# Gated cross attention with a quantised FFN: context taken in transposed, and the second down chunk made in halves

### What is the reference?

```python
# x (8, 256, 256), context ctx_1024 (8, 256, 256), 4 heads of 64
def _L0_xattn_ref(x, context, mask, Wq, Wkv, Wo):
    q = (x @ Wq).reshape(B, N, H, D).transpose(0, 2, 1, 3)
    kv = (context @ Wkv).reshape(B, M, 2, H, D).transpose(2, 0, 3, 1, 4)
    k, v = (kv[0], kv[1])
    attn = jnp.einsum('bhnd,bhmd->bhnm', q, k) * SCALE
    attn = jnp.where(mask[:, None, :, :], attn, -jnp.inf)
    attn = jax.nn.softmax(attn, axis=-1)
    out = jnp.einsum('bhnm,bhmd->bhnd', attn, v)
    out = out.transpose(0, 2, 1, 3).reshape(B, N, C)
    return out @ Wo

def _L0_ffn_ref(x, w_gate, w_up, w_down):      # w_gate, w_up (768, 256), w_down (256, 768)
    # act_qdq: round to 16 bits by the maximum of the whole tensor
    # lpbq_dequant: weights of 4 bits, one scale for each block of 32
    x = act_qdq(x)
    up = act_qdq(x @ lpbq_dequant(w_up).T)
    gate = act_qdq(x @ lpbq_dequant(w_gate).T)
    sig = fixed_qdq_u16(jax.nn.sigmoid(gate))
    gate = act_qdq(gate * sig)
    o = act_qdq(gate * up)
    return o @ lpbq_dequant(w_down).T

x = x + jnp.tanh(g_xattn[0]) * _L0_xattn_ref(_layernorm(x, axis=-1), ctx_1024, mask_BxSxS2_bf1, Wq, Wkv, Wo)
x = x + jnp.tanh(g_ffn[0]) * _L0_ffn_ref(_layernorm(x, axis=-1), w_gate, w_up, w_down)
```

### What does the change do?

The context comes into the kernel with its last two axes swapped, and the swap is made before the launch. ScalarE makes the high part of it straight from the loaded tile, GpSimd the low part (VectorE for batch 0). The context transposes are gone, and those of the input stand earlier in a step. GpSimd's weight passes, masks and the remainder of `wo` are put in another order. In the last step ScalarE takes the copy that VectorE had, weight copies and one normalisation are ScalarE's and come later, and PSUM banks are dealt out anew. The counts of warming matmuls change. In the down projection VectorE signs chunk 1 in two halves, ScalarE makes the high part of each, and the signs of chunk 2 stand ahead of the low part of chunk 1.

```diff
--- before.py
+++ after.py
...
 FIRST_C = 3
-HIGH_C = 2
+HIGH_C = 1
 OC = TT * P
...
 SIG_STEPS = 65536.0
-WARM_START, WARM_FIRST, WARM_XQ, WARM_GATE = 34, 8, 35, 16
+WARM_START, WARM_FIRST, WARM_LAST, WARM_XQ, WARM_GATE = 34, 8, 12, 24, 14
 BUSY_UP, BUSY_GATED, BUSY_PRODUCT, BUSY_TILE, BUSY_DOWN = 10, 8, 52, 9, 12
...
     out_view = out.rearrange("b (p t) d -> p b (t d)", t=TT)
-    ctx_view = ctx_in.rearrange("b (t p) d -> p b t d", p=P)
+    ctx_view = ctx_in.rearrange("b (c p) m -> p b c m", p=P)
     mask_view = mask.rearrange("b (p t) k -> p b (t k)", t=TT)
...
             u_scaled h_scaled u_sign_in uq_abs_done hq_done o_done o_scaled
-            oq_done x_done sign_done signed_done ol_done oh_half u_first_in oq_first oq_second signed_first oh_first ol_first x_first sign_first down_ready ys_done x_stored y_added0 y_added1 y_added2 y_added3 ys_last y_last scale_done""".split()
+            oq_done x_done sign_done signed_done ol_done oh_half u_first_in oq_first oq_second signed_first signed_one oh_first ol_first x_first sign_first down_ready ys_done x_stored y_added0 y_added1 y_added2 y_added3 ys_last y_last scale_done""".split()
         s = {n: sem(n) for n in names}
...
                 for b in range(2):
-                    at_least(sp, "tc_ready", 2 * i + b - 1)
-                    sp.dma_start(ctx_sb[b][:, :, :], ctx_view[:, bass.ds(2 * i + b, 1), :, :].rearrange("p o t d -> p (o t) d")) \
+                    at_least(sp, "ctxT_done", 2 * i + b - 1)
+                    sp.dma_start(ctx_sb[b][:, :, :], ctx_view[:, bass.ds(2 * i + b, 1), :, :].rearrange("p o c m -> p (o c) m")) \
                         .then_inc(ctx_in_done[b], 16)
...
 
+            def context_low(u):
+
+                pool.wait_ge(s["ctxT_hi"], u + 1)
+                pool.tensor_tensor(flat(ctxT[1]), flat(ctx_sb[u % 2]), flat(ctxT[0]).bitcast(f32), ALU.subtract).then_inc(s["ctxT_done"], 1)
+
             def mask_numbers(part):
...
             low_of("wkv_hi", 2, wkv_sb, wkv, slice(D, 2 * D), "wv_lo")
+            pool.wait_ge(s["wq_lo"], 1)
             mask_numbers(slice(0, 2))
             inverse_root(LN_PARTS[1], 2)
-            mask_numbers(slice(2, B))
-            low_of("wo_hi", 1, wo_sb, wo, slice(0, D), "wo_lo")
+            context_low(1)
             inverse_root(LN_PARTS[2], 3)
...
             divide(0)
+            low_of("wo_hi", 1, wo_sb, wo, slice(0, D), "wo_lo")
+            mask_numbers(slice(2, B))
+            context_low(2)
             divide(1)
...
                 if u < B:
+                    context_low(u)
+                if u == 5:
+                    weight_product(1)
+                if u == 6:
+                    weight_relative(0)
+                if u == 7:
+                    weight_high(1)
+                if u < B:
                     divide(u - 1)
...
                     weight_product(0)
-                    weight_product(1)
                 if u == 5:
                     weight_high(0)
-                    weight_relative(0)
                 if u == 6:
                     weight_low(0)
-                    weight_high(1)
                 if u == 7:
                     weight_relative(1)
+                if u == B:
                     weight_low(1)
...
 
+            def context_high(u):
+                act.wait_ge(ctx_in_done[u % 2], 16 * (u // 2 + 1))
+                act.activation(flat(ctxT[0]), flat(ctx_sb[u % 2]), ACT.Copy).then_inc(s["ctxT_hi"], 1)
+
             def step(u, first, project, score, attend, between=(), normalise=True):
...
                 if project:
-                    at_least(act, "tc_ready", u + 1)
-                    act.activation(flat(ctxT[0]), slot[1], ACT.Copy).then_inc(s["ctxT_hi"], 1)
+                    if u != 1:
+                        context_high(u)
                     for f in between[1:2]:
...
             step(0, 0, True, False, False, (lambda: high("wq", wq_sb, wq),))
+            context_high(1)
             high("wo", wo_sb, wo)
...
             last_probabilities(0, (0, 1))
-            weight_out(0, (0,))
             norm2(B - 1, 1)
-            last_probabilities(1, (0,))
+            last_probabilities(1, (0, 1))
             for qt in range(TT):
...
                 act.activation(last_values(0, qt), last_pv[qt][:, 0:CT * P].rearrange("p (c n) -> p c n", c=CT), ACT.Copy).then_inc(s["outT_hi"], 1)
+            weight_out(0, (0,))
+            norm2(B, 0)
             weight_out(0, (1,))
...
 
-                act.wait_ge(s["signed_done"], c + 1)
+                if c > 1:
+                    act.wait_ge(s["signed_done"], c + 1)
                 for tt in range(TT):
+                    if c == 1:
+                        act.wait_ge(s["signed_one"], tt + 1)
                     act.activation(o16[0][:, :, c * OC + tt * P:c * OC + (tt + 1) * P], o_sign[k][:, :, tt * P:(tt + 1) * P], ACT.Copy) \
...
             act.activation(y_scale[:, :], y_row[:, :], ACT.Identity, scale=SOT).then_inc(s["scale_done"], 1)
-            act.wait_ge(s["signed_done"], 1)
-            product_int(2, 0)
-
             for c in range(HIGH_C, B):
...
 
-            def keep_warm(n):
+            def keep_warm(n, dst=bank[4]):
 
                 for _ in range(n):
-                    pe.matmul(bank[4][:, 0:P], ident_bf[:, :], ident_bf[:, :], start=True, stop=True)
+                    pe.matmul(dst[:, 0:P], ident_bf[:, :], ident_bf[:, :], start=True, stop=True)
 
...
                     probabilities(1)
-                def context_transposes():
-
-                    pe.wait_ge(ctx_in_done[b], 16 * (i + 1))
-                    if isinstance(u, int) and u == 1:
-                        pe.wait_ge(s["kT_done"], 1)
-                    else:
-                        at_least(pe, "v_done", u)
+                def input_transposes():
+
+                    at_least(pe, "xn_ready", u + 1)
+                    if attend:
+                        at_least(pe, "x1_done", u - 1)
                     for ct in range(CT):
-                        for tt in range(KT):
-                            mm = pe.transpose(slot[1][:, ct * M + tt * P:ct * M + (tt + 1) * P], ctx_sb[b][:, tt, ct * P:(ct + 1) * P], ident[:, :])
-                    mm.then_inc(s["tc_ready"], 1)
-
-                if project and not (score and not attend):
-                    context_transposes()
+                        for tt in range(TT):
+                            mm = pe.transpose(slot[0][:, ct * S + tt * P:ct * S + (tt + 1) * P], xn[:, tt, ct * P:(ct + 1) * P], ident[:, :])
+                    mm.then_inc(s["tx_ready"], 1)
+
+                if project and attend:
+                    input_transposes()
                 if attend:
...
                     scores(0)
-                if score and not attend:
-                    context_transposes()
-                if project:
-                    at_least(pe, "xn_ready", u + 1)
-                    if attend:
-                        at_least(pe, "x1_done", u - 1)
-                    for ct in range(CT):
-                        for tt in range(TT):
-                            mm = pe.transpose(slot[0][:, ct * S + tt * P:ct * S + (tt + 1) * P], xn[:, tt, ct * P:(ct + 1) * P], ident[:, :])
-                    mm.then_inc(s["tx_ready"], 1)
+                if project and not attend:
+                    input_transposes()
                 if isinstance(u, int) and u == 0:
...
                     at_least(pe, "ctxT_done", u + 1)
+                    if isinstance(u, int) and u == 1:
+                        pe.wait_ge(s["kT_done"], 1)
+                    else:
+                        at_least(pe, "v_done", u)
                     if isinstance(u, int):
...
                     at_least(pe, "outT_done", u - 1)
+                    pe.wait_ge(s["wo_lo"], 1)
                     if not project:
...
             step(0, 1, True, True, False)
-            pe.wait_ge(s["wo_lo"], 1)
             with pe.Fori(1, B // 2) as i:
...
             def last_values(qt):
-                pe.wait_ge(s["ptA_done"], 3 * (B - 1) + qt + 2)
-                if qt == 1:
-                    pe.wait_ge(s["ptD_done"], B)
-                    pe.wait_ge(s["x1_done"], B)
+                pe.wait_ge(s["ptA_done"], 3 * (B - 1) + 2 * qt + 2)
                 for hp in range(H // 2):
...
                 pe.wait_ge(s["outT_done"], B + qt)
+                if qt == 1:
+                    pe.wait_ge(s["x1_done"], B)
                 passes(last_y[qt][:, 0:D], [(outT[e][:, ct, qt * P:(qt + 1) * P], wo[f][:, ct, :]) for ct in range(CT) for e, f in PASSES]) \
...
             def before_output():
-                pe.wait_ge(s["exp_done"], TT * B - 1)
+                pe.wait_ge(s["smax_done"], 2 * (TT * B - 1))
                 weight_transposes(0, (0,))
                 pe.wait_ge(s["v_done"], B)
+                keep_warm(WARM_LAST, bank[7])
                 last_probabilities(0)
...
 
-                pe.wait_ge(s["xq16_done"], c + 1)
```

(54 more changed lines are left out.)

### Where does the old version spend its time?

How to read it: one execution, slowest core, us unless ns; L and a number is a source line. 1 busy time by engine, 2 the same in 40 slices (tenths; PEclk the granted TensorE clock), 3 DMA queues, 4 the chain that set the end, 5 groups by cost and what they waited for, 6 DMA issues and landing times.

```text
span 268.4 us, 5105 instructions
## 1 busy us (share of the span) xinstructions
PE 241.5 (90%) x1834; PEld 172.6 (64%) x1834; DVE 222.9 (83%) x493; ACT 196.5 (73%) x349; POOL 117.3 (44%) x111
## 2 busy tenths in 40 slices
PE   6987999999999999686999999998994896989994
PEld 6866797989877888575645554443341342568884
DVE  2898799998798787896866673599999899999985
ACT  3386777878999893954466546999999996548840
POOL 3557092529686979211400930799700800001221
PEclk9999999999999999997999999999999999999999
DMA  7896101001000000004100000000000895000577
GB/s 238 250 350 220 43 0 42 7 32 39 3 0 1 0 0 1 2 0 169 68 0 0 2 0 0 1 2 0 0 0 1 162 197 110 2 0 7 73 85 152
DMA packets 10722, 15.18 MB, mean 57 GB/s; under 512 B 976, under 2 KB 6608, under 8 KB 10704
## 3 DMA queue, kind: packets, MB, share of 16 engines
q0 software_dynamic: 2304, 4.72, 11.1%
q1 hardware_dynamic: 7856, 9.44, 10.6%
q10 hardware_dynamic: 544, 0.79, 0.8%
HBM read 8.13 MB, written 3.67 MB: 44 GB/s over the span
## 4 chain that ended last, share of the span: by engine, by line
PE 54%; DVE 19%; ACT 16%; issue 7%; POOL 3%; ACTq 0%; DVEq 0%; POOLq 0%
PE pair L689 21%; PE s_ps L689 15%; PE pair L709 4%; ACT xqT L625 4%; PE s_ps L740 3%; PE pair L679 3%; PE pair L769 3%; DVE prob L1088 3%; ACT prob L493 2%; ACT u_sb L614 2%; DVE g_sb L1356 2%; ACT w_in L629 1%; PE pair L919 1%; ACT uq L620 1%; POOL prob L313 1%
## 5 line engine op out<-in xcount | busy, mean ns | idle before, releaser
L689 PE MATMUL s_ps<-xqT,w_in 128*128 128x512 f16 (+1 forms) x240 | 54.2, 379 | 1.5 <-ACT u_sb L614 1.4
L689 PEld LDWEIGHTS s_ps<-xqT,w_in 128*128 128x128 f16 (+1 forms) x240 | 22.9, 98 | 29.3 <-issue 3.4
L313 POOL TENSOR_TENSOR prob<-prob,inv_sum 128x1024 f32<-128x1024 f32 x14 | 26.5, 1894 | 26.9 <-DVE inv_sum L1099 26.9
L493 ACT ACTIVATE prob<-prob,neg_max 128x256 f32<-128x256 f32 x64 | 31.8, 500 | 5.5 <-DVE neg_max L1094 5.4
L397 POOL TENSOR_SCALAR gq<-g_sb,f_gate,ones 128x1024 int16<-128x1024 f32 x12 | 23.1, 1939 | 13.0 <-DVE f_gate L1287 13.0
L684 PE MATMUL pair<-wdT,ident 128*128 128x512 f16 x108 | 24.5, 379 | 4.2 <-DVE row_max L1356 2.6
L1088 DVE CUSTOM_DVE_ANT_0 prob<-s_ps,mask_add 128x256 f32<-128x256 f32 x64 | 23.2, 420 | 1.4 <-PE s_ps L740 1.2
L421 POOL DMA_DIRECT2D out_x<-w_in x6 | 5.2, 872 | 43.9 <-DVE w_in L1395 43.9
L684 PEld LDWEIGHTS pair<-wdT,ident 128*128 128x128 f16 x108 | 10.5, 99 | 17.1 <-DVE row_max L1356 3.5
L709 PE MATMUL pair<-ident,prob 128*128 128x128 f32 x112 | 15.7, 279 | 2.7 <-POOL prob L313 2.4
L587 ACT ACTIVATE g_sb<-s_ps 128x512 f32<-128x512 f32 x16 | 9.5, 597 | 11.1 <-PE s_ps L689 10.9
(11 more groups left out here) (178 smaller groups left out, 609.4 us busy)
## 6 DMA issues: line engine op xcount, KB each, us to landing
ctx_sb<-in_ctx SPq DMA_DIRECT2D x8, 256.0 KB, 3.8
out_x<-x_all SPq DMA_DIRECT2D x8, 256.0 KB, 3.1
uq<-u_sb POOLq DMA_DIRECT2D x4, 384.0 KB, 10.2
out_x<-w_in POOLq DMA_DIRECT2D x6, 256.0 KB, 3.9
x_all<-in_x SPq DMA_DIRECT2D x1, 1024.0 KB, 11.2
uq<-u_sb POOLq DMA_DIRECT2D x2, 512.0 KB, 5.5
w_nat<-in_L_ffn_w_gate SPq DMA_DIRECT2D x1, 768.0 KB, 12.9
w_nat<-in_L_ffn_w_up SPq DMA_DIRECT2D x1, 768.0 KB, 14.7
```

Source lines behind the costliest of these rows:

```text
L313: pool.tensor_tensor(prob[:, qt, :, :], prob[:, qt, :, :], inv_sum[:, qt * H:(qt + 1) * H].unsqueeze(2).to_broadcast([P, H, M]), ALU.mult) \
L493: last = act.activation(prob[:, qt, h, :], prob[:, qt, h, :], ACT.Exp, bias=neg_max[:, qt, h:h + 1], scale=SCALE, accum_out=psum_row[:, k: ...
L689: mm = pe.matmul(dst, w, r, start=start and n == 0, stop=stop and n == len(pairs) - 1)
```

### How fast was the old version?

| what | value |
|---|---|
| median of 3 runs | 270.58 us (270.48 to 272.08) |
| profiled execution, its own time | 270.19 us |
| its span | 268.4 us |
| TensorE busy | 241.5 us (90%) |
| VectorE busy | 222.9 us (83%) |
| ScalarE busy | 196.5 us (73%) |
| GpSimd busy | 117.3 us (44%) |
| mean granted clock of TensorE | 0.993 |
| chain that ended last | TensorE 54%, VectorE 19%, ScalarE 16%, issue 7%, GpSimd 3% |

### What happened to the run time?

Run time went down by 2.5%.

The changed kernel takes 264.00 us (median of 4, 263.76 to 265.13) against 270.84 us of the kernel before on the same chip (median of 4, 270.48 to 272.08). The ratio is 0.9748, with a 95% interval of 0.9705 to 0.9790: faster by 2.5%. The profiled execution took 265.13 us, with a span of 263.3 us against 268.4. Their ratios are to the kernel before. The intervals of all those that build on the changed kernel overlap its own, so what such a run changes is judged by the stretches of its trace first and by its median second.

What follows compares the result with a forecast made beforehand. The prediction took a relay of engines as the bound, with TensorE throughout the chain in the steps of batches 2 to 4. Its gains, 2.8 + 1.6 + 1.1 + 1.0 + 0.5 = 7.0 us, led from 270.6 to 263.6 us, range 260.8 to 267.2.

Steps and rivals of the forecast that it cites:

- the steps: Steps 2 to 7 of attention: dropping context transposes saves 0.54 us a step, 3.2 us in six, of which 2.8 us is kept.
- the start: Ahead of the first step: transposes and VectorE's context remainder go, row statistics come earlier, first division starts sooner; 1.6 us.
- the last step: Last batch: 0.59 us maximum leaves the chain ahead of the last variance, ScalarE normalises one batch, copies weights later; 1.1 us.
- could follow: Steps 2 to 7: VectorE sheds its 0.60 us context remainder, so it keeps up as TensorE's work shrinks; 2.8 us kept.
- the way to a slower kernel: Six steps: GpSimd, with 1.27 us more each, becomes the bound and TensorE's clock stays lower; 273 us, chance 0.03 (slower by over 1%).
- The warming: Ahead of the FFN: 24 warming matmuls (2.3 us) replace 35 (3.37 us), transposes wait for the high part alone; 1.0 us.
- The down projection: Chunk 1 in halves lets chunk 2's signs precede its low part, so a copy comes about 0.5 us earlier.

### Why was the prediction right in sum and wrong in its largest term?

The forecast was 263.6 us in a range of 260.8 to 267.2, and the kernel took 264.00 us. That the sum came out is in part luck: the steps were put 2.5 us too high, and the start and the last step together 1.5 us too low.

**The main cause.** The gain of 6.8 us (270.84 to 264.00 us) comes mostly from the ends of the attention stage and not from the transposes that the change removes in its steps. In the traces the first division, GpSimd's multiplication of the first batch's probabilities by their inverse sums, ends 2.5 us earlier, the last step to the global maximum is 1.7 us shorter, the way from there to the first gate matmul 0.9 us, and the start of the down projection 0.6 us. The profiled execution of the changed kernel also lost 0.9 us to a context load that landed late. With the loads of two contexts issued in another order the kernel took 264.04 us, and its trace has no such delay: the same four stretches give 2.7, 1.7, 0.9 and 0.6 us and the steps 0.3 us, 6.2 us of span. The transposed context put alone into the kernel before took 270.40 us, a ratio of 0.999 (0.9954 to 1.0026). Two other runs size parts of the ends: with the row statistics of the second step put back the changed kernel took 265.16 us, and with two weight copies put back between the probability copies of the last step 264.80 us.

**Steps 2 to 7: the step of the reasoning that failed.** The prediction read a chain that was TensorE throughout as "TensorE's work is the bound", priced each step at the 0.54 us of its four context transposes, and counted 2.8 us kept. Measured over steps 3 to 7, from the second division of batch 1 to that of batch 6, it was 0.3 us: 64.21 to 63.92 us. Step 2 took 10.4 us in both kernels once the late load is left out. TensorE was in a loop with ScalarE. After the value projection ScalarE copies the values (0.60 us) and one head's probabilities (0.50 us) before TensorE may write the next ones, and the context transposes filled that gap. With them gone alone, the spacing of steps 3 and 4 stayed at 12.54 to 12.56 us, and the chain showed ScalarE's two copies where they had been. What the change gains here it gains since it moves the input transposes into the gap: with them put back between the scores, steps 3 and 4 took 12.55 us again instead of 12.43 and 12.34 us. The prediction also priced all six steps alike, though in the kernel before the chain was TensorE's only to about 65 us and went through ScalarE's weight copies and VectorE in the later steps. Steps 5, 6 and 7 gained nothing: 13.57, 13.25 and 12.28 us before, 13.57, 13.30 and 12.28 us after.

**Why even then only 0.1 to 0.2 us a step.** With the gap filled, TensorE would need about 12.0 us, an estimate (12.55 less 0.54), but other loops were almost as long. Division on GpSimd, transposes, scores, row maxima, exponentials and sums take 12.28 us in step 7. With GpSimd's second division left out for half of the keys (0.85 us less work) step 7 fell to 11.90 us and steps 5 and 6 by 0.6 and 0.4 us, and the kernel took 262.24 us. Steps 3 and 4 did not move (12.44 and 12.33 us): there, by the chain, VectorE's run from the query copies through the residual to the weight scales is as long; no run shortened it. The prediction's remark that VectorE, with 0.60 us less to do, could follow was thus too hopeful: three loops lay within 0.3 us of each other, and it counted on the longest alone. The 1.27 us of GpSimd's context remainder, feared as the way to a slower kernel, made no step longer by more than 0.05 us, though in steps 5 and 6 the chain does pass through a weight pass of GpSimd (2.75 us at 61.37 us).

**The start: 1.6 us forecast, 2.5 us measured.** The mechanism was right and the size was off. Two runs part it by the end of the first division, 25.59 us before. With the transposed context alone it was 24.61 us, 1.0 us earlier. With the whole change but the row statistics in their old place it was 24.08 us. With these moved too it was 23.10 us, and 22.83 to 22.93 us in three more traces. So the statistics are worth 1.0 to 1.2 us: GpSimd's inverse roots are done before the first sums, and the first of the two divisions need not wait for them. The 0.5 us between 24.61 and 24.08 belong to VectorE's lost remainder and the new order on GpSimd, which no run parts. The first sums are ready 1.4 us earlier (20.27 to 18.84 us on VectorE). In this belongs VectorE's remainder of the query weights: it took 1.47 us while GpSimd made mask numbers, and 0.91 us in the changed kernel, where only GpSimd's remainder of the value weights was still under way. The mask numbers now wait for it, but its earlier beginning was enough: with the transposed context alone it took 0.91 us too, without that wait. The Trainium skill, page "SBUF — State Buffer", section "SBUF: two separate sides", says that VectorE and GpSimd share one pair of ports as an exclusive lock, which a VectorE instruction with two SBUF inputs takes against a GpSimd instruction that reads SBUF, and that the later one is held for the whole instruction of the other; by that rule the trace agrees, as the same instruction took 0.68 us in three runs where GpSimd was idle.

**The last step: 1.1 us forecast, 1.7 us measured.** The maximum of 0.59 us ahead of the last variance did leave the chain, as the prediction said, and it mentioned the later weight copies without a price. They are worth 0.9 us of the 1.7: with them put back the stretch was 22.85 us long instead of 21.96 us.

**The warming: 1.0 us forecast, 0.9 us measured, but half by another cause.** The prediction took 3.37 us for 35 warming matmuls and 2.3 us for 24 as a price by number, and put the transposes' wait for the high part alone into the same 1.0 us. Those 35 ran at the lower clock: the granted clock fell from 1.00 to 0.61 at 124 us of the kernel before, after TensorE had been busy for 0.15 of 2 us. That is the lower of the two levels, 1.2 GHz, for most of the stretch. In the profiled execution of the changed kernel the clock stayed at 1.00, the 24 took 1.50 us, and VectorE's rounding of the input was what the transposes waited for. With 35 and 16 warming matmuls and the wait for both halves put back the clock stayed at 1.00 too, and the way to the first gate matmul was 0.45 us longer; VectorE's remainder was what it waited for, so that wait gives about half. The other 0.5 us go with the clock, and they are not safely the change's: in the trace of the changed kernel with the row statistics put back, with the same code in this place, the clock fell to 0.64 and 0.51, the 24 took 2.72 us and the stretch 5.02 us instead of 4.69. The Trainium skill, page "TensorE: Matmul & The Clock Gate", section "What's actually happening", describes two clock levels that follow how busy TensorE has been; the rows of the kernel before agree, as the clock fell behind its idle time and came back while it was busy.

**The down projection: 0.5 us forecast, 0.64 us measured.** Chunk 1 in halves and the earlier signs of chunk 2 bring chunk 2 from 12.31 to 11.67 us behind the last maximum. TensorE is solid from there in both kernels (15.73 and 15.72 us from chunk 2 to the last pair of chunks). It was read from the traces alone, and no run undoes it; the way to chunk 2 is 11.66 to 11.67 us in all seven traces that have the change, and 12.30 to 12.31 us in the two without it.

**What stays open.** The parts of the last step beyond the weight copies (0.8 us) were not parted, nor was the last 0.5 us of the start. With the old warming counts and the old wait put back the changed kernel took 266.11 us by its median, which is more than the 0.45 us explain. And the medians gained 1.7 us more than the profiled executions. The late load is 0.9 us of that; the granted clock of the executions goes along with the rest, but no run holds the clock fixed.

### What carries over to other kernels?

A chain that names one engine throughout does not say that this engine's work is the bound. Ask of each piece what would have released the next one had it not been there: work that sat in front of a wait for a buffer was free here, and taking it out bought nothing until other work was moved into its place. Where several engines pass one tile round, add up each loop by its own rows before pricing a cut, since the gain ends at the second longest. And at the two ends of a pipelined stage, where nothing overlaps, moved work shows in the time: 0.5 us of statistics gave 1.0 to 1.2 us, since a second engine waited for them, and 1.5 us of copies gave 0.9 us. A single trace can also hold an accident, here a load that landed late or a fall of the clock, so set the same stretch of several traces beside each other before you price it.

### What did the runs show of the hardware?

The granted clock can fall within a stage that the kernel before passes undisturbed, and then it eats a gain. In the kernel before with the transposed context alone the first division ended 1.0 us earlier, TensorE was busy for 0.82 and 1.09 of 2 us in two stretches ahead of the second step, and then the clock fell (columns are the busy time of PE, PEld, which is TensorE's weight load, DVE, ACT and POOL, the granted clock, the DMA share and GB/s):

```profile
22.00:24.00 2.00, 0.82 (x6) 0.38 (x4) 2.00 (x7) 0.73 (x3) 2.00 (x2) 1.00 0.84 308
24.00:26.00 2.00, 1.09 (x7) 0.85 (x8) 1.83 (x13) 0.86 (x2) 0.61 (x1) 0.90 0.53 180
26.00:28.00 2.00, 2.00 (x10) 1.67 (x11) 0.14 (x1) 1.28 (x3) 0.00 (x0) 0.50 0.04 14
28.00:30.00 2.00, 2.00 (x20) 1.70 (x20) 1.15 (x4) 0.18 (x2) 0.00 (x0) 0.74 0.00 0
```

Eight probability transposes took 1.97 us there, against 1.12 us in the kernel before, and from the end of the first division to the second division of batch 1 it was 11.79 us instead of 10.38 us: 1.4 us lost after 1.0 us gained. In the kernel before the clock was 1.00 in the same place, though TensorE was busy for only 0.58 of the 2 us ahead of it.

A granted clock of 1.00 in these rows did not rule out a slow TensorE at the start. In two of the seven traces of kernels that have the change, that with the input transposes put back and that with half of the second division left out, the first twelve matmuls of the projection took 2.91 and 2.86 us, against 1.69 us in the changed kernel, and the four input transposes ahead of them 1.11 us in both, against 0.66 us. The granted clock reads 1.00 throughout, neither edit touches this code, and GpSimd's first division began 1.2 to 1.4 us later than in the changed kernel.
